# Second attention: the ring of the transposed scores over seven PSUM banks in its last part

**Trace summary.** One profiled execution on the slowest core, in us unless ns is written; L12 is line 12 of the kernel. 1 busy time (PEld: TensorE's weight loads), 2 busy tenths in 40 slices (PEclk: granted clock), 3 DMA queues, 4 the chain that ended last, 5 costly groups with the idle time before them and its releaser, 6 DMA issues. The chain is left out here.

```text
span 2660.6 us, 41889 instructions
## 1 busy us (share of the span) xinstructions
PE 2288.9 (86%) x12536; PEld 1556.2 (58%) x12536; DVE 1791.9 (67%) x3724; ACT 1673.3 (63%) x3045; POOL 723.1 (27%) x992
## 2 busy tenths in 40 slices
PE   6956595568999999999999999799569999997995
PEld 3633363347878787877787788465335444434663
DVE  4888798875777677767776777532568778744523
ACT  3779587946777777777777777323217777774232
POOL 0215411543321432143225422046220000100163
PEclk9978797878999999999999999899769999998998
DMA  1011102131000000000000000412360101000124
GB/s 50 1 40 63 64 1 74 56 127 44 21 13 13 22 21 13 13 26 17 13 13 25 17 1 1 128 58 84 97 195 1 49 2 49 2 1 4 52 88 142
DMA packets 77559, 113.14 MB, mean 43 GB/s; under 512 B 23860, under 2 KB 51860, under 8 KB 74644
## 3 DMA queue, kind: packets, MB, share of 16 engines
q1 hardware_dynamic: 66776, 89.55, 10.7%
q0 software_dynamic: 10560, 20.86, 2.6%
HBM read 67.25 MB, written 39.58 MB: 40 GB/s over the span
## 5 line engine op out<-in xcount | busy, mean ns | idle before, releaser
L1425 DVE TENSOR_TENSOR aa_pt_lo<-psum,aa_pt_hi 128x512 fp32r<-128x512 f32 x544 | 350.4, 685 | 82.8 <-ACT aa_pt_hi L1355 80.2
L1899 DVE TENSOR_REDUCE ab_part_max<-psum 128x2 f32<-128x1024 f32 (+3 forms) x320 | 327.0, 1062 | 93.9 <-PE psum L1745 92.0
L1355 ACT ACTIVATE aa_pt_hi<-psum 128x512 fp32r<-128x512 f32 x544 | 297.7, 598 | 116.0 <-PE psum L1285 113.1
L1847 ACT ACTIVATE ab_prob<-psum 128x512 f32<-128x512 f32 (+3 forms) x640 | 296.9, 541 | 100.3 <-PE psum L1774 96.5
L1412 DVE CUSTOM_DVE_ANT_0 aa_prob<-psum,bias 128x512 f32<-128x512 f32 (+2 forms) x480 | 278.6, 598 | 117.2 <-PE psum L1275 98.1
L1239 POOL TENSOR_TENSOR x<-aa_y_out,x 128x256 f32<-128x256 f32 x256 | 188.7, 737 | 353.0 <-ACT aa_y_out L1373 308.4
L1273 PE MATMUL psum<-ka_hi,aa_q_hi 128*128 128x512 f32 (+3 forms) x640 | 268.0, 419 | 10.8 <-POOL aa_q_lo L1207 8.0
L1285 PE MATMUL psum<-ident,aa_prob 128*128 128x128 f32 x1600 | 252.9, 274 | 6.8 <-issue 5.4
L1347 ACT ACTIVATE aa_prob<-aa_prob,aa_neg_max 128x128 f32<-128x128 f32 (+11 forms) x192 | 228.0, 1189 | 44.0 <-DVE aa_neg_max L1418 42.4
L1774 PE MATMUL psum<-b_q_stack,b_k_stack 64*128 64x512 f32 (+3 forms) x640 | 229.4, 432 | 15.3 <-ACT ab_prob L1847 10.7
L1296 PE MATMUL psum<-aa_pt_hi,c_stack 128*128 128x512 f32 x544 | 233.6, 429 | 5.9 <-ACT aa_out_t L1362 4.3
(11 more groups left out here) (346 smaller groups left out, 4753.3 us busy)
## 6 DMA issues: line engine op xcount, KB each, us to landing
q_rows<-ixt_q_out SPq DMA_DIRECT2D x64, 256.0 KB, 2.0
aa_q_row<-q_rows SPq DMA_DIRECT2D x64, 256.0 KB, 2.6
f_back<-done SPq DMA_DIRECT2D x16, 512.0 KB, 8.0
w<-in_w SPq DMA_DIRECT2D x6, 896.0 KB, 9.6
x<-in_hidden SPq DMA_DIRECT2D x2, 2048.0 KB, 11.3
b_q_stack<-stash_q_hi SPq DMA_DIRECT2D x12, 256.0 KB, 4.2
b_k_stack<-stash_k_hi SPq DMA_DIRECT2D x12, 256.0 KB, 4.7
ixt_wq_n<-in_Wq_nope_T SPq DMA_DIRECT2D x2, 1024.0 KB, 5.3
```

The source lines that it names most:

```text
L1355: nc.scalar.activation(pt_hi[(TB[t] + j) % RING][:], turn_bank[(TB[t] + j) % RING], ACT.Copy).then_inc(pt_hi_done, 1)
L1425: nc.vector.tensor_tensor(pt_lo[ring][:], turn_bank[(TB[t] + j) % RING], pt_hi[ring][:].bitcast(F32), ALU.subtract).then_inc(pt_lo_done, 1)
L1847: nc.scalar.activation(prob[i % 2][h][:, 0:w], t_bank[slot % RING][:, 0:w], ACT.Exp).then_inc(t_taken, 1)
L1899: nc.vector.tensor_reduce(part_max[e % 2][:, at:at + 5:4, part], s_pair[pair % 2][:, :, 0:w], AX.X, ALU.max).then_inc(s_used, 1)
```

**Starting point.**

| what | value |
|---|---|
| time, median of 3 runs (lowest to highest) | 2668.33 us (2663.47 to 2684.12) |
| the profiled execution: its own time, its span | 2662.5 us, 2660.6 us |
| PE, DVE, ACT, POOL busy, whole span | 2288.9, 1791.9, 1673.3, 723.1 us |
| exponentials of attention B, L1847, x640 | 296.9 us busy, 100.3 us idle before them, 96.5 of it ended by a transposed score L1774 |
| transposed scores, L1774, x640 | 229.4 us busy, 15.3 us idle before them, 10.7 of it ended by an exponential |
| maxima of attention B, L1899, x320 | 327.0 us busy |
| 2340 to 2360 us, with both passes: PE, DVE, ACT busy | 18.96, 16.56, 16.62 us of 20 |
| 2380 to 2390 us, second pass alone: PE, DVE, ACT busy | 8.19, 0.00, 7.91 us of 10 |
| granted TensorE clock, 2360 to 2370, 2370 to 2380, 2380 to 2400 us | 1.00, 0.66, 1.00 |

**Computes.**

```python
S, HIDDEN, HEADS, HEAD_DIM, SLOPE = 2048, 256, 16, 16, 0.0625
c_kv = hidden_states @ w_dkv.T
q = (hidden_states @ w_q.T).reshape(B, S, HEADS, HEAD_DIM)
k = (c_kv @ w_uk.T).reshape(B, S, HEADS, HEAD_DIM)
v = (c_kv @ w_uv.T).reshape(B, S, HEADS, HEAD_DIM)
scores = jnp.einsum('bqhd,bkhd->bhqk', q, k) * scale
scores = scores + alibi_bias(S)[None, None]      # -SLOPE * (i - j) where j <= i, else -inf
attn = jax.nn.softmax(scores, axis=-1)
out = jnp.einsum('bhqk,bkhd->bqhd', attn, v).reshape(B, S, HIDDEN)
return out @ w_o.T
```

**Modification.**

`FREED` is the number of the first ring slot (a transposed score, a turned maximum or a flip) that comes after the last score of the first pass; it is the first transposed score of quad 141. Slots below it keep banks 4 to 6. From it on, slots go in turn over banks 0 to 6, and each waits until the bank's last occupant has been read (`LEFT`). At `FREED` itself TensorE also waits until VectorE has read all pairs of the first pass (`s_used` at `PAIRS`). The order of the instructions on every engine is the same as before.

```diff
+    LAST_S = max(n for n, what in enumerate(STEPS) if what[0] == "s")
+    FREED = min(SLOT[what] for what in STEPS[LAST_S:] if what in SLOT)
+    HOME, LEFT, last_in = [], [], {}
+    for slot in range(SLOTS_USED):
+        home = 4 + slot % RING if slot < FREED else (slot - FREED) % (4 + RING)
+        HOME.append(home)
+        LEFT.append(last_in.get(home, -1) + 1)
+        last_in[home] = slot
...
-        s_bank, t_bank, o_bank = bank[0:4], bank[4:4 + RING], bank[7]
+        s_bank, o_bank = bank[0:4], bank[7]
...
+                def wait_home(slot):
+                    if slot == FREED:
+                        pe.wait_ge(s_used, PAIRS)
+                    if LEFT[slot]:
+                        pe.wait_ge(t_taken, LEFT[slot])
...
                 def transposed_score(i, h):
...
-                    out, at = t_bank[slot % RING], slice(base(h), base(h) + R_MAX + 1)
+                    out, at = bank[HOME[slot]], slice(base(h), base(h) + R_MAX + 1)
...
-                    if slot >= RING:
-                        pe.wait_ge(t_taken, slot - RING + 1)
+                    wait_home(slot)
...
                 def flip(e):
...
-                    pe.wait_ge(t_taken, slot - RING + 1)
+                    wait_home(slot)
...
-                    nc.scalar.activation(prob[i % 2][h][:, 0:w], t_bank[slot % RING][:, 0:w], ACT.Exp).then_inc(t_taken, 1)
+                    nc.scalar.activation(prob[i % 2][h][:, 0:w], bank[HOME[slot]][:, 0:w], ACT.Exp).then_inc(t_taken, 1)
```

More of the change, by code:

```diff
@@ L1751, in turn_max @@
                     pe.wait_ge(max_ready, e + 1)
-                    if slot >= RING:
-                        pe.wait_ge(t_taken, slot - RING + 1)
-                    nc.tensor.transpose(t_bank[slot % RING][0:4 * GB, 0:P], row_max[e % 2][:], const["ident"][:]).then_inc(t_ready, 1)
+                    wait_home(slot)
+                    nc.tensor.transpose(bank[HOME[slot]][0:4 * GB, 0:P], row_max[e % 2][:], const["ident"][:]).then_inc(t_ready, 1)
                 def transposed_score(i, h):
@@ L1795, in flip @@
                     pe.wait_ge(kept, e + 1)
-                    pe.wait_ge(t_taken, slot - RING + 1)
+                    wait_home(slot)
                     for j in range(CH // P):
-                        last = nc.tensor.transpose(t_bank[slot % RING][:, j * P:(j + 1) * P], o_rows[e % 2][:, j * P:(j + 1) * P],
+                        last = nc.tensor.transpose(bank[HOME[slot]][:, j * P:(j + 1) * P], o_rows[e % 2][:, j * P:(j + 1) * P],
                                                    const["ident"][:])
@@ L1854, in negate @@
                         act.wait_ge(max_in[e % 2], e // 2 * GB * 16)
-                    nc.scalar.activation(neg_max[e % 2][:], t_bank[slot % RING][0:4 * GB, 0:P], ACT.Copy,
+                    nc.scalar.activation(neg_max[e % 2][:], bank[HOME[slot]][0:4 * GB, 0:P], ACT.Copy,
                                          scale=-1.0).then_inc(t_taken, 1)
@@ L1870, in store_sums @@
                     nc.scalar.activation(o_sums[:, 4 * c:4 * c + 4, g * GB:(g + 1) * GB, :],
-                                         t_bank[slot % RING].rearrange("p (j h d) -> p j h d", h=GB, d=32)[:, :, :, 0:DHB + 1],
+                                         bank[HOME[slot]].rearrange("p (j h d) -> p j h d", h=GB, d=32)[:, :, :, 0:DHB + 1],
                                          ACT.Copy).then_inc(t_taken, 1)
```

**Outcome.** Change in run time: -0.69%.

| | kernel before | kernel after |
|---|---|---|
| median of 19 runs, on the same chips | 2664.47 us | 2652.56 us |
| mean of 19 runs | 2670.3 us | 2651.8 us |
| lowest to highest | 2659.59 to 2685.44 us | 2645.56 to 2657.07 us |
| ratio of the means, 95% interval | | 0.9931 [0.9913, 0.9948] |
| profiled execution: its time, its span | 2662.5, 2660.6 us | 2648.0, 2646.1 us |

The change saves 18.4 us of the mean, 11.9 us of the median; the prediction had 8.2 us.

What follows compares the result with a forecast made beforehand. The prediction took a loop between TensorE and ScalarE to bound the last 50 us of attention B. It summed 6.0 + 1.2 + 1.2 - 0.2 = 8.2 us saved, giving 2660 us, between 2651 and 2669.

Steps and rivals of the forecast that it cites:

- this loop between TensorE and ScalarE: Last 50 us of attention B: fourth score waits 0.45 us for its quad's first exponential; ScalarE idles 0.52 us per full quad.
- a half clock that lasts through the full quads: Changed kernel's eleven full quads: TensorE clock stays fallen, program about 2674 us; chance 0.02 for slower by over 1%.
- a quad at half clock: Changed kernel's full quads if the clock fall lasted: some 3.2 us each, eight weighings taking 1.91 us instead of 1.05.
- the earlier weighing: Ahead of the eleven full quads: first weighing of a full quad starts about 1.2 us earlier, not behind its successor's exponential.
- the new wait: Wait for the last maximum delays quad 141 by about 0.7 us, negated maxima by about 0.2; only 0.2 us count.
- The exponentials of the full quads: Eleven full quads become bound by ScalarE at 2.06 us each instead of 2.61, saving 6.0 us.
- the narrow quads: Three narrow quads behind the eleven full ones, each with a like gap, save about 1.2 us.

**Why the prediction was right in its mechanism and wrong in its size.**

The main cause of the measured outcome is a wait of TensorE inside each quad (the transposed scores, the exponentials and the weighing of four heads). With three banks, the fourth transposed score waited for the first exponential of its own quad, and 1.05 us of weighing, and with it the next quad's scores, stood behind that wait. The trace of the kernel before has 0.52 us of idle time on ScalarE in each full quad of 2.59 us; with the wait gone the quads come every 1.96 us and the gap is gone. With seven banks but the old wait put back the kernel took 2666.14 us, the same as before (ratio 0.9997), and the idle times came back to the hundredth; with only four banks it took 2653.05 us (ratio 0.9938, against 0.9931 with seven banks).

**What bounds the last part, and what takes its place: right.** The prediction named this loop between TensorE and ScalarE, and said that a full quad would afterwards be bound by ScalarE's exponentials. In the trace after, 52 exponentials stand in one unbroken run of 24.39 us.

**The direction: right. The size: wrong, 8.2 us forecast and 18.4 us measured in the mean.** The forecast time, 2660 us, was counted from a median of 2668.3 us of three runs. Two steps failed, and two more terms were somewhat small.

**First failed step: the loop was priced at full clock alone, on one trace.** The prediction treated a half clock that lasts through the full quads as a danger of the changed kernel, worth 2674 us in all. It belongs to the kernel before, whose three known runs already held one of 2684.1 us beside one of 2663.5. Two profiled executions of that kernel, unchanged, at 2676.1 and 2676.2 us, show it: granted clock 0.50 for 34.1 and 47.8 us, a full quad of 4.04 us in place of 2.59, and the last stretch of the second pass, from the last maximum to the first reciprocal, 61.0 and 65.2 us long, where it takes 50.9 in a short execution and 38.5 after the change. Of the 19 runs of the kernel before that were timed beside the change, 11 average 2663.2 us and 8 average 2680.1 us. The 19 runs after average 2651.8 us, so 11.3 us separate them from the short ones, and 8/19 of 16.9 us, 7.1 us, are the share of the long ones: 11.3 + 7.1 = 18.4 us. The last stretch accounts for 10.1 and 14.3 us in the two profiled long executions; none above 2676.2 us was profiled, so where the longest, up to 2685.4 us, lose the rest is open. No run of the two kernels in which the fourth score no longer waits, with seven banks or with four, 29 in all, has a mean clock below 0.928 or a time above 2657.1 us; with seven banks and the wait put back, two of ten runs took 2679.4 and 2682.9 us at 0.920 and 0.921. That the long executions end with the wait is measured. Why they do, the runs do not settle.

For a quad at half clock the prediction had 3.2 us. That is what TensorE's own longer times add up to (1.91 us of weighing and 1.29 us for scores); for the changed kernel no run shows it, as its full quads ran at full clock. It is not the price in the kernel before, whose loop has more links: 0.65 us for the first exponential, 0.72 us for the fourth score, 1.84 us of weighing, 0.83 us until the next exponential can start, together 4.04 us. Only the first does not grow when the clock falls.

The Trainium skill, "TensorE: Matmul & The Clock Gate", section "Part 1: The HAM clock gate", says that the array's clock is let through in full or by half according to how busy TensorE has lately been, so that idle time costs speed later. The traces agree on the two levels, 1.00 and 0.50 over whole stretches. The work of single stretches does not sort them here: the changed kernel had 0.51 us of work in a stretch of 2 us and kept 1.00, and the kernel before had 1.30 us in the stretch where its clock fell. Nor does it tell which execution becomes a long one: in three stretches of 2 us at 0.50, TensorE was busy for 1.78, 2.00 and 2.00 us in a short execution, whose clock then rose, and for 1.81, 2.00 and 1.87 us in a long one, whose clock stayed.

**Second failed step: the part from the last maximum to the exponentials of quad 146, the first of eleven full quads in steady rhythm.** Forecast were 1.2 us from the earlier weighing less 0.2 us for the new wait; measured were 3.5 us. The earlier weighing came as forecast: quad 144 is the first whose scores need the negated maxima of the last rows, and from its first score to the first weighing of a full quad pass 3.23 us after the change and 4.39 us before, 1.2 us less. What the sum left out is that even the short executions of the kernel before lose the clock there, 0.50 for 6.8 us. Behind the start of that weighing, the weighing itself (1.91 us in place of 1.05), the flip (four transposes, 1.12 us in place of 0.66) and the first scores of quad 146 take longer, so that its exponentials start 3.72 us after it before and 2.10 us after the change: 1.6 us. The row of 1.91 us was in the prediction, as a price of a danger and not as time to be won. The last 0.7 us lie ahead of quad 144: from the first issue of the DMA of the negated maxima to that quad's first score pass 3.11 us after the change and 3.83 us before (3.11 us with four banks, 3.6 to 3.8 us in the other profiled executions with the old wait). Why that should be shorter is open.

**The terms of the sum.** The exponentials of the full quads were taken at 2.06 us, the length of a run of four; in an unbroken run quads start 1.96 us apart, because the end of one exponential overlaps the next one's start: a single one of 128x512 shows 0.6 us in these traces, and in the run they start 0.49 us apart. The eleven quads took 28.66 us before and 11 x 1.96 = 21.56 us after, which makes the term 7.1 us in place of 6.0, and 1.7 us are left for the narrow quads in place of 1.2.

**The new wait for the last maximum: forecast at 0.2 us, and nothing is lost in the changed kernel.** Added alone to the kernel before, it left full quads as they were, let the DMA of the negated maxima start 3.19 us after the last row maximum in place of 2.45 us, and made the last stretch 0.6 us longer, 51.5 against 50.9 us. In the changed kernel that DMA starts 2.47 us after the last row maximum. The first quad behind the wait, quad 141, makes up for the delay: its fourth score waits for no exponential, and from its first score to the weighing behind it pass 0.8 us where the kernel before needs 1.5.

**What to carry to other kernels.**

A ring of buffers that is one shorter than the burst between two pieces of other work (here three banks for four scores) makes a loop of two engines' latencies: look for an idle time that both engines show in turn in each round, and count the buffers that the burst needs; here one bank more gave nearly all. Such a loop, priced at full clock, costs more than the trace shows if the clock can fall in it, since every TensorE link of the chain grows (here the fourth score from 0.42 to 0.72 us and the weighing from 0.98 to 1.84) and nothing else runs that could hide it. And a spread of the times before that falls into two groups is part of what a change may win: look at the granted clock of each run ahead of pricing a change by one trace.

**What the runs showed of the hardware that had not been expected.**

The same program, on the same data, ran through the same 30 us at a granted clock of 1.00 in some executions and 0.50 in others, without anything different ahead of it that the stretches show; the mean clock over the whole program, about 0.930 in the short executions and 0.917 to 0.926 in the long ones, tells them apart. TensorE counted as busy for 9.35 of 10 us there at 0.50, and the clock stayed where it was. In all six profiled executions in which the fourth score waits, the clock fell within 3 us of the end of the wait for the DMA of the negated maxima, and it stayed at 0.50 for 6.8 us in four of them and for 34.1 and 47.8 us in the two long ones; with four banks and no such wait it fell too, for 3.4 us, and with seven, in the one trace that there is, it did not.
